# Input normalisation in one batch, and extra constant matmuls ahead of the heads in the second and fourth attention

**Trace summary.** The page is one execution under the profiler, slowest core; times in us unless marked ns, Lnnn a source line. Parts: engine busy times, 40 slices in busy tenths (PEclk is TensorE's granted clock), DMA queues, the critical chain, the costliest instruction groups (busy, mean ns, idle before and its releaser), DMA issues.

```text
span 2588.5 us, 46505 instructions
## 1 busy us (share of the span) xinstructions
PE 1783.6 (69%) x16482; PEld 1199.8 (46%) x16482; DVE 1309.4 (51%) x3012; ACT 820.1 (32%) x1362; POOL 986.1 (38%) x1572
## 2 busy tenths in 40 slices
PE   3999998902804666568944899975888666664392
PEld 2878887301803454235832334432555444441292
DVE  6766665030155556143487355553666577762011
ACT  1222222400302545211212777751222144441131
POOL 0444444045173555150240244550111376651524
PEclk9999999955956888589976899986999878775696
DMA  4000000011562000031623677731000000000363
GB/s 175 2 0 0 0 0 2 0 63 62 161 47 22 2 1 1 1 118 52 194 94 109 239 301 290 289 153 37 1 0 0 0 1 1 1 1 14 98 206 98
DMA packets 87638, 183.63 MB, mean 71 GB/s; under 512 B 24144, under 2 KB 68304, under 8 KB 82640
## 3 DMA queue, kind: packets, MB, share of 16 engines
q1 hardware_dynamic: 69952, 127.68, 13.6%
q0 software_dynamic: 17408, 53.84, 8.4%
q10 hardware_dynamic: 144, 0.33, 0.0%
HBM read 157.18 MB, written 24.64 MB: 70 GB/s over the span
## 4 chain that ended last, share of the span: by engine, by line
PE 35%; issue 21%; DVE 17%; POOL 16%; ACT 6%; DMA 4%; POOLq 1%; SPq 0%; DVEq 0%; ACTq 0%
PE ps L1768 4%; PE ps L1735 3%; PE ps L1748 2%; POOL slots_x L1945 2%; ACT slab L1239 2%; POOL arena L951 2%; POOL slab L1961 2%; DMA arena<-fac_d 2%; PE ps L1470 2%; PE ps L727 2%; PE ps L1154 2%; DVE stats_sb L274 1%; PE ps L526 1%; PE ps L448 1%; PE ps L467 1%
## 5 line engine op out<-in xcount | busy, mean ns | idle before, releaser
L392 PE MATMUL ps<-const_sb,xns_sb 128*128 128x128 f32 x192 | 48.3, 371 | 218.1 <-POOLq L1983 176.6
L1239 ACT ACTIVATE slab<-slab,const_sb 128x2560 f32<-128x2560 f32 x64 | 155.2, 2427 | 41.6 <-DMA arena<-fac_d 41.5
L951 POOL TENSOR_TENSOR arena<-arena,rs_sb 128x1024 f32<-128x1024 f32 x64 | 121.6, 1900 | 119.2 <-DVE rs_sb L903 119.2
L727 PE MATMUL ps<-const_sb,arena 128*128 128x128 f32 x512 | 95.0, 346 | 102.3 <-POOL arena L951 102.3
L1154 PE MATMUL ps<-slab,arena 128*32 128x320 f32 x2048 | 161.4, 459 | 4.3 <-ACT slab L1239 4.2
L1934 POOL DMA_INDIRECT slab<-in_experts,wrow_sb x48 | 47.0, 980 | 287.1 <-PE ps L1768 118.3
L1814 ACT ACTIVATE arena<-ps,slab 128x256 f32<-128x256 f32 x160 | 67.2, 471 | 272.9 <-PE ps L1735 271.6
L2111 ACT ACTIVATE arena<-ps 128x512 f32<-128x512 f32 (+1 forms) x104 | 62.1, 597 | 275.4 <-PE ps L2048 275.4
L2058 PEld LDWEIGHTS ps<-slab,arena 128*128 128x128 f32 (+1 forms) x832 | 104.7, 191 | 78.7 <-DVE arena L2148 44.4
L392 PEld LDWEIGHTS ps<-const_sb,xns_sb 128*128 128x128 f32 x192 | 28.8, 180 | 235.3 <-POOLq L1983 106.1
L1725 PE MATMUL ps<-const_sb,arena 128*128 128x128 f32 x128 | 25.2, 283 | 163.3 <-DMA arena<-slots_x 102.0
(11 more groups left out here) (271 smaller groups left out, 4578.6 us busy)
## 6 DMA issues: line engine op xcount, KB each, us to landing
slab<-pos_d SPq DMA_DIRECT2D x32, 2560.0 KB
slab<-in_experts POOLq DMA_DIRECT2D x16, 578.0 KB, 4.2
arena<-slots_x SPq DMA_DIRECT2D x64, 128.0 KB
slots_y<-slab SPq DMA_DIRECT2D x64, 128.0 KB, 2.7
slots_x<-zeros_sb SPq DMA_DIRECT2D x1, 3072.0 KB, 27.6
slab<-in_wa SPq DMA_DIRECT2D x1, 2304.0 KB, 14.1
ctx_sb<-in_ctx_t SPq DMA_DIRECT2D x1, 2048.0 KB, 19.3
xn_sb<-in_mask SPq DMA_DIRECT2D x1, 2048.0 KB, 11.2
```

What stands on the lines that cost most here:

```text
L392: i = pe.transpose(out_ps[:, u * P:(u + 1) * P], xns_sb[:, u * D:(u + 1) * D], ident)
L727: i = pe.transpose(PTB[:, c * P:(c + 1) * P], ex[t % 3][:, c * P:(c + 1) * P], ident)
L951: pool.tensor_tensor(e, e, rs_sb[:, (2 + t % 2) * H:(3 + t % 2) * H].unsqueeze(2).broadcast_to([P, H, S]), ALU.mult).then_inc(sem["probs_r ...
L1239: act.activation(h, h, ACT.Abs, scale=PLACE_SCALE, bias=const("minus_key")).then_inc(sem["distances_ready"], 1)
```

**Timings so far.**

| what | value |
|---|---|
| time, median of 3 | 2595.84 us (2593.14 to 2596.96) |
| the profiled execution's own time, and its span | 2590.47 us, 2588.5 us |
| mean granted TensorE clock over the span | 0.834 |
| busy: PE, PEld, DVE, ACT, POOL | 69%, 46%, 51%, 32%, 38% |
| chain that ended last: PE, issue, DVE, POOL | 35%, 21%, 17%, 16% |

**Computes.**

```python
# x: 64 sequences of 64 tokens, 128 features; ctx: the same shape
x = x + tanh(g_xattn[0]) * attention0(layernorm(x), ctx, ctx)      # 16 heads of 64
x = x + tanh(g_ffn[0])   * experts0(layernorm(x))                  # 8 experts, top 2
x = x + tanh(g_xattn[1]) * attention1(layernorm(x), ctx, ctx)      # 16 heads of 8
x = x + tanh(g_ffn[1])   * experts1(layernorm(x))
x = x + tanh(g_xattn[2]) * deformable_attention(layernorm(x), ctx)
x = x + tanh(g_ffn[2])   * experts2(layernorm(x))
x = x + tanh(g_xattn[3]) * attention3(layernorm(x), ctx, ctx, positions)  # 16 heads of 8, a bias by distance
x = x + tanh(g_ffn[3])   * experts3(layernorm(x))
# layernorm(x): (x - mean) / sqrt(var + 1e-5) over the 128 features
# attention1/3: softmax(q k^T / sqrt(8)) v, heads joined, times W_o
```

**Patch.** The layer norm of the input is done for all 32 tiles at once: all statistics on VectorE, one inverse square root over a [128, 32] tile, then the normalising of groups 0, 2, 4, 6 and 7 on VectorE and of 1, 3 and 5 on ScalarE, into `xn_sb`, which is wide enough for all groups; the transposes go to two banks in turn. The scaling of the bias rows by the gains comes after it. In the attentions with L = 1 and 3 TensorE, before it waits for the evicted probabilities, multiplies a 128 x 128 tile of ones four times with 256 columns of the query weights into the bank of the heads; the matmuls of the heads then overwrite it.

```diff
--- before.py
+++ after.py
@@ -728,11 +728,14 @@
                 i.then_inc(sem["probs_turned"], 1)
 
             def heads(pe, t):
-                pe.wait_ge(sem["probs_t_ready"], n("probs_t_ready", t + 1))
-                pe.wait_ge(sem["vm_ready"], n("vm_ready", t + 1))
                 if t:
                     pe.wait_ge(sem["heads_ready"], n("heads_ready", t))
                 pe.sem_inc(sem["pe_passed"], 1)
+                for _ in range(4):
+                    pe.matmul(HT, const("ones"), w_attn(L, "q")[:, 0:64].unsqueeze(1).broadcast_to([P, 4, 64]), start=True,
+                              stop=True)
+                pe.wait_ge(sem["probs_t_ready"], n("probs_t_ready", t + 1))
+                pe.wait_ge(sem["vm_ready"], n("vm_ready", t + 1))
                 for c in range(HP):
                     at = 32 * (c % 4)
                     i = pe.matmul(HT[at:at + 32, c // 4 * P:(c // 4 + 1) * P], vm[t % 5][:, c * 32:(c + 1) * 32],
@@ -2201,8 +2204,86 @@
             act.wait_ge(sem["rows_loaded"], 16)
             act.activation(gain_sb[:], row("g"), ACT.Tanh).then_inc(sem["gains_ready"], 1)
 
+        START = [arena[:, 0:6 * NT], arena[:, 192:192 + 2 * NT], arena[:, 256:256 + NT], arena[:, 288:288 + NT],
+                 arena[:, 320:320 + NT], arena[:, 352:352 + NT]]
+        START_ACT = (1, 3, 5)
+        START_DVE = tuple(g for g in range(NG) if g not in START_ACT)
+
+        def start_dve(dve):
+
+            stats, moments, v, a, y, shifted = START
+            dve.wait_ge(sem["x_start_loaded"], 16)
+            for t in range(NT):
+                if t == GT:
+                    dve.wait_ge(sem["x_loaded"], 16)
+                i = dve.bn_stats(stats[:, 6 * t:6 * t + 6], x_tiles(t, 1))
+            i.then_inc(sem["ln_stats_done"], NG)
+            dve.wait_ge(sem["ln_stats_done"], NG)
+            for t in range(NT):
+                i = dve.bn_aggr(moments[:, 2 * t:2 * t + 2], stats[:, 6 * t:6 * t + 6])
+            i.then_inc(sem["ln_aggr_done"], NG)
+            dve.wait_ge(sem["ln_aggr_done"], NG)
+            pairs = moments.rearrange("p (t c) -> p t c", c=2)
+            dve.tensor_scalar(v, pairs[:, :, 1], EPS, -0.5, ALU.add, ALU.mult).then_inc(sem["ln_shifted"], NG)
+            dve.wait_ge(sem["ln_shifted"], NG)
+            dve.tensor_scalar(a.bitcast(I32), v.bitcast(I32), 1, None, ALU.logical_shift_right).then_inc(
+                sem["ln_shifted"], NG)
+            dve.wait_ge(sem["ln_shifted"], 2 * NG)
+            dve.tensor_scalar(y.bitcast(I32), a.bitcast(I32), -1.0, float(0x5F3759DF + 0x40000000 - 0x00400000),
+                              ALU.mult, ALU.add).then_inc(sem["ln_guessed"], NG)
+            dve.wait_ge(sem["ln_guessed"], NG)
+            for k in range(3):
+                dve.tensor_tensor(a, y, y, ALU.mult).then_inc(sem["newton_steps_dve"], NG)
+                dve.wait_ge(sem["newton_steps_dve"], NG * (3 * k + 1))
+                dve.tensor_tensor(a, a, v, ALU.mult).then_inc(sem["newton_steps_dve"], NG)
+                dve.wait_ge(sem["newton_steps_dve"], NG * (3 * k + 2))
+                dve.scalar_tensor_tensor(y, a, 1.5, y, ALU.add, ALU.mult).then_inc(sem["newton_steps_dve"], NG)
+                dve.wait_ge(sem["newton_steps_dve"], NG * (3 * k + 3))
+            dve.scalar_tensor_tensor(shifted, pairs[:, :, 0], -1.0, y, ALU.mult, ALU.mult).then_inc(
+                sem["newton_steps"], 12 * NG)
+            for g in START_DVE:
+                for t in range(g * GT, (g + 1) * GT):
+                    i = dve.tensor_scalar(xn_sb[:, t * D:(t + 1) * D], x_tiles(t, 1), moments[:, 2 * t:2 * t + 1],
+                                          y[:, t:t + 1], ALU.subtract, ALU.mult)
+                i.then_inc(sem["rows_normalised"], 1)
+            dve.wait_ge(sem["rows_normalised"], len(START_DVE))
+            dve.sem_inc(sem["rows_normalised"], len(START_ACT))
+
+        def start_act(act):
+
+            _, _, _, _, y, shifted = START
+
+            def normalise(g):
+                for t in range(g * GT, (g + 1) * GT):
+                    i = act.activation(xn_sb[:, t * D:(t + 1) * D], x_tiles(t, 1), ACT.Identity, scale=y[:, t:t + 1],
+                                       bias=shifted[:, t:t + 1])
+                i.then_inc(sem["xn_centred"], 1)
+
+            act.wait_ge(sem["x_loaded"], 16)
+            act.wait_ge(sem["newton_steps"], 12 * NG)
+            for g in range(NG):
+                if g + 1 in START_ACT:
+                    normalise(g + 1)
+                ln_act(act, g, bank(6 + g % 2), g * GT, GT)
+            act.wait_ge(sem["xn_centred"], len(START_ACT))
+            act.sem_inc(sem["xn_centred"], len(START_DVE))
+
+        def start_pe(pe):
+
+            for g in range(NG):
+                if g in START_ACT:
+                    pe.wait_ge(sem["xn_centred"], START_ACT.index(g) + 1)
+                else:
+                    pe.wait_ge(sem["rows_normalised"], START_DVE.index(g) + 1)
+                if g > 1:
+                    pe.wait_ge(sem["xt_group_ready"], (g - 1) * GT)
+                pe.sem_inc(sem["pe_passed"], 1)
+                for t in range(g * GT, (g + 1) * GT):
+                    i = pe.transpose(bank(6 + g % 2)[:, (t % GT) * P:(t % GT + 1) * P], xn_sb[:, t * D:(t + 1) * D],
+                                     ident)
+                i.then_inc(sem["xn_turned"], 1)
+
         def setup_dve(dve):
-            dve.memset(zeros_sb[:], 0.0).then_inc(sem["zeros_ready"], 1)
             dve.wait_ge(sem["gains_ready"], 1)
             for k, name in enumerate(("bu0", "bo1", "bo2")):
                 i = dve.tensor_scalar(gbias_sb[:, k * D:(k + 1) * D], row(name), gain_sb[:, k:k + 1], None, ALU.mult)
@@ -2275,12 +2356,7 @@
         def _(pe):
             pe.wait_ge(sem["consts_loaded"], 16)
 
-            def first(g):
-
-                if positive(g * GT):
-                    pe.wait_ge(sem["xt_group_ready"], g * GT)
-                ln_pe(pe, g, bank(7), GT)
-            groups(pe, first)
+            start_pe(pe)
             pe.wait_ge(sem["xt_group_ready"], NT)
             if stop_after > 0:
                 a0_pe(pe)
@@ -2299,7 +2375,7 @@
         def _(act):
             act.dma_start(rows_sb[:], rows_in.broadcast_to([P, NROWS])).then_inc(sem["rows_loaded"], 16)
             setup_act(act)
-            groups(act, lambda g: ln_act(act, g, bank(7), g * GT, GT))
+            start_act(act)
             act.wait_ge(sem["cols_loaded"], 16)
             if stop_after > 0:
                 a0_act(act)
@@ -2316,12 +2392,9 @@
 
         @block.vector
         def _(dve):
+            dve.memset(zeros_sb[:], 0.0).then_inc(sem["zeros_ready"], 1)
+            start_dve(dve)
             setup_dve(dve)
-
-            def first_rows(g):
-                ln_dve(dve, g, g * GT, GT, True, own=True)
-                ln_all_dve(dve, g, g, g * GT, GT)
-            groups(dve, first_rows)
             dve.wait_ge(sem["cols_loaded"], 16)
             dve.wait_ge(sem["consts_loaded"], 16)
             if stop_after > 0:
@@ -2341,7 +2414,9 @@
 
         @block.gpsimd
         def _(pool):
-            groups(pool, lambda g: pass_on(pool, g))
+            pool.wait_ge(sem["rows_normalised"], NG)
+            pool.wait_ge(sem["xn_centred"], NG)
+            pool.sem_inc(sem["xn_ready"], NG)
             pool.wait_ge(sem["bias_ready"], 1)
             pool.wait_ge(sem["ctx_loaded"], 16)
             if stop_after > 0:
```

**Estimate beforehand.** It took the start to be bound by VectorE's group-by-group norms and the second and fourth attention by TensorE's falling clock. From 2595.8 us it took 13 (start) and 8 (filler with clock): 2575 us, range 2543 to 2618.

**Outcome.** Change in run time: -0.76%.

| | before | after |
|---|---|---|
| time, median of 6 each | 2594.49 us (2591.83 to 2604.10) | 2577.26 us (2571.21 to 2582.79) |
| ratio | | 0.9924, 95% interval 0.9906 to 0.9942 |
| span of the profiled execution | 2588.5 us | 2569.2 us |
| mean granted TensorE clock | 0.834 | 0.858 |

What follows compares the result with a forecast made beforehand.

Steps and rivals of the forecast that it cites:

- The start: Input norm before the first attention: batching lets its matmuls begin near 36 us instead of 49.2, 13 us saved, all on the path.
- statistics and aggregation: Input norm on VectorE: in one batch eight times 0.88 + 0.39 us, 10 us.
- the Newton chain: Input norm on VectorE: small Newton operations run once instead of eight times, by estimate 3 us.
- from the first normalised group to the last eviction: Input norm: normalising, turning and evicting eight groups at about 1.7 us a group, 13 us.
- The filler's cost: Second and fourth attention: four constant matmuls cost 1.8 us a tile, 56 us an attention, mostly delaying heads, output, next scores.
- The clock's return: Second and fourth attention: most clock falls go; at clock 1.0 TensorE's old work takes 28 and 40 us less.
- The sum: Filler cost against clock return: nothing gained in the second attention, 8 us gained in the fourth.
- The strongest objection: Clock still falls in group-norm waits, each tile pays about 1 us, 64 us in all: 2645 us; slower given 0.21.

**Why the prediction was right, and which terms were not.**

The main cause of the measured ratio of 0.9924 (20 us, 15 to 24; the medians differ by 17 us) is double, in about equal parts. The input norm in one batch, without the filler, took 0.9966 of the time before (5 to 12 us saved); the four constant matmuls a tile, with the old norm, took 0.9958 (7 to 14 us saved); multiplied they make 0.9924. The forecast of 2575 us against 2577.26 us was near, but its split was not: it gave 13 us to the norm, more than the batch gained in the end, and 8 to the filler, near the low end of what that gained. That the two misses nearly cancel is luck.

**The start: right in size and mechanism, too large in what reaches the end.** The forecast had the first attention begin near 36 us instead of 49.2, "all on the path". It began at 35.2 us. The terms: statistics and aggregation 8.6 us (10 forecast; 32 aggregations in a row took 2.2 us, not eight times 0.39), the Newton chain 3.7 us (3 forecast), from the first normalised group to the last eviction 12.7 us (13 forecast, at ScalarE's pace for normalising). The batch saves, not the sharing with ScalarE: with all groups normalised on VectorE the last stretch took 9.7 us and the attention began still earlier, at 32.2 us. Nor was it the second bank or the wider buffer: in the kernel before VectorE waited only 1.7 us in all from 10 to 50 us. Each of its groups took 5.0 us, 2.6 of them the twelve small operations of the inverse square root, which the batch runs once.

At the end of the program, though, the batch alone gained 5 to 12 us, not 14. Where the rest goes is open, and no one stage takes it. In two pairs of profiles without the filler the start gave 13.8 and 14.4 us and the span 5.1 and 13.2 us; in a pair with the filler in both it was 14.3 and 15.9 us. In the first pair the difference is lost in pieces of 0.2 to 2.7 us along the whole program. The deformable attention was suspected: it took 296.5 and 299.6 us in two profiles of the kernel before, 298.3 and 296.2 us in two with the batched norm, so the loss there does not come each time.

**The filler's cost: the step that did not hold.** The forecast took 56 us an attention (1.8 us a tile), mostly as delay of the heads, the output and the next scores. That "mostly" did not fit its own sum, which sets the cost against a return of at most 28 and 40 us and so lets through at most 28 and 32 us. In the second attention the filler was 66.2 us of matmul time, but TensorE's idle time fell from 88.6 to 46.9 us, by 41.7. So only 24.5 us of it lengthened the stage. The wait for the evicted probabilities (9.7 us) went to nothing, that for GpSimd's scaling fell from 48.7 to 30.8 us, that for ScalarE's normalising from 24.8 to 12.3 us: when TensorE came later, what it used to wait for was there. In the fourth attention 66.9 us of filler met 39.6 us of shrinking idle time, and 27.3 us were left. There the wait for GpSimd's scaling shrank little, from 53.6 to 47.1 us, and idle time ahead of the scores, for which the profile names no releaser, went from 15.2 to 1.2 us.

**The clock's return: right in kind.** The forecast expected most falls to go and at most 28 and 40 us back. The granted clock rose from 0.79 to 0.90 and from 0.75 to 0.89; with two levels, full and half, this means that the share of the time at half speed fell from 42% to 20% and from 50% to 22%. The old work took 28.5 us less (169.4 to 140.9) and 32.3 us less (178.0 to 145.7). Before, TensorE's matmuls often ran at half speed after waiting for GpSimd, which takes the Newton steps of a group norm ahead of the scaling: after such a wait of 2.9 us, at a granted clock of 0.50, the eight transposes of one tile took 1.94 us instead of the 1.09 us at 1.00. The first row is from the kernel before, the second from the changed one:

```profile
866.25 1.94 PE L727 MATMUL ps<-const_sb,arena 128*128 128x128 f32 x8 [2.87 <-POOL arena L951]
```

```profile
864.33 1.09 PE L727 MATMUL ps<-const_sb,arena 128*128 128x128 f32 x8
```

In the changed kernel some of these falls remain, and a fall makes the filler dear as well: one tile's four matmuls took 2.9 us across a fall (granted clock 0.66) instead of 2.0. The Trainium skill, "TensorE: Matmul & The Clock Gate", section "What's actually happening", puts it as "the default state is throttled, and activity releases the throttle"; the trace agrees, with the clock going from 0.79 to 0.90 when idle time went from 34% to 18% of the stage.

**The sum.** Cost on the path less return: 24.5 - 28.5 = -4.0 us in the second attention, 27.3 - 32.3 = -5.0 us in the fourth. The single terms are good to some 4 us, since neighbouring groups of matmuls overlap in the profile; the differences are those of the stages' lengths. The forecast had 0 and -8. The strongest objection was that the clock goes on falling in the long waits for the group norms and each tile pays about 1 us, 64 us in all (its sum gives 2647 us rather than the stated 2645). Its price was nearly right, 52 us or 0.8 us a tile; what failed in it is the clock, which gave 61 us back. With eight matmuls a tile the return runs out: the clock had only 0.90 to 0.95 left to gain, the old work of the second attention gained 6.5 us more, the added filler was 52 us, of which 28 lengthened the stage, and the whole kernel took 2611.5 us, 0.48% more than before the change.

**What to carry to other kernels.**

A chain of small dependent operations that is repeated for each group costs its fixed part each time; where the data for all groups is there, do it once for all columns. Matmuls of constants can pay for themselves where TensorE's clock keeps falling, but only while what they push back was waiting anyway: add up filler time, the idle time that goes, and what the old matmuls get back. Try the amount: four a tile gained 0.42% here, and eight lost about 0.8% against none (from 1.0048 with eight and 0.9966 with the batch alone).

**What the runs showed of the hardware.**

An operation of VectorE on 128x32 elements took 0.19 us where one on 128x4 took 0.16, and from start to start 0.30 instead of 0.20 us: eight times the columns for half as much time again. The Trainium skill, "VectorE: DVE Perf Modes", section "The TRN2 errata — SBUF-src ops pay a fixed extra latency per instruction", says that the fixed cost is paid by each instruction, not by each element; these rows agree, with 0.03 us more of duration for 28 more columns. The Newton chain over all columns, after:

```profile
19.77 0.19 DVE L2236 TENSOR_TENSOR arena<-arena 128x32 f32<-128x32 f32 x1
20.07 0.19 DVE L2238 TENSOR_TENSOR arena<-arena 128x32 f32<-128x32 f32 x1
```

and over four columns, before:

```profile
8.71 0.16 DVE L366 TENSOR_TENSOR shift_sb<-rstd_sb 128x4 f32<-128x4 f32 x1
8.90 0.16 DVE L368 TENSOR_TENSOR shift_sb<-shift_sb,newt_sb 128x4 f32<-128x4 f32 x1
```

The same code at the same place need not take the same time. The first sixteen matmul instructions of the first attention took 2.05 us in the changed kernel's profile and 3.68 us in that of the batched norm alone, though the granted clock reads 1.00 there in both, so the profile doesn't show the cause. The deformable attention, untouched by the change, took 296.2 to 305.8 us over eight profiles of six kernels, at a granted clock of 0.98 to 0.94, and differed by 2 and 3 us between two profiles of one and the same kernel, at 0.96 each time.
